# Routed experts on sorted blocks of 128 rows, in a four-stage transformer kernel

## The edit

The eight routed experts and the shared one are separated. For each row the kernel works out its place in a list per expert (a count by matmul), and GpSimd scatters the normalised row, with its number, into a table in device memory that a copy of 9.3 MB filled earlier. The lists are cut into 23 blocks of 128 rows, enough for any routing. For each block SyncE loads the rows from an address in a register; TensorE transposes them, multiplies by gate and up of the block's expert, picked by a register, transposes the hidden values and multiplies by the down weights, all on plain fp32 operands. GpSimd stores the result by the row's number; at the end both results of each row are read back and added with the row's weights. The shared expert is done in eight tiles of 128 rows, with three rounded terms as before. Several constants, loads and buffers are laid out anew for it. The diff, cut to its core:

```diff
+F2 = F // 2
+BLOCKS = 2 * T // P + E - 1
+SLOTS = 8 * T + (BLOCKS - 2 * T // P) * P
+ROW = DM + 1
+NXB = 6
+NYB = 3
...
-    for m, (ft, c) in enumerate(ORDER):
-        yield from at(END + m, m, "gate", "up", "cw", "down")
-        if c == 1 and ft + FIRST < FT:
-            yield from at(END + m, ft + FIRST, "w_split")
+    yield END + AT["m_blocks3"], "m_blocks", 0
+    for j in range(WCHUNKS):
+        yield END - 10 + 0.4 * j, "w_split", j
+    for b in range(B - 1):
+        yield END - 6.5 + 1.3 * b, "x_split", b
+    yield END + AT["x_split3"], "x_split", B - 1
+    for i in range(NT):
+        t = END + 0.72 * i + (0.1 if i >= NT - 2 else 0)
+        yield from at(t, i, "s_gu", "s_T", "s_down")
...
+            for c in range(8):
+                sp.dma_start(d["slots"][T * c:T * c + T, :], d["fill"][T * c:T * c + T, :]).then_inc(s["ld_fill"], 16)
+            sp.dma_start(d["slots"][8 * T:SLOTS, :], d["fill"][8 * T:SLOTS, :]).then_inc(s["ld_fill"], 16)
             sp.wait_ge(s["x2_done"], NT)
-            for i in range(FT):
-                if i >= 4:
-                    sp.wait_ge(s["wsplitL"], i - 3)
-                sp.dma_start(wr[i % 4], d["moe"][i]).then_inc(s[f"ld_moe{i % 4}"], 16)
+            sp.dma_start(eraw[:, 0:5632], d["gu"]).then_inc(s["ld_routed"], 16)
+            sp.dma_start(eraw[0:F2, 5632:7680], d["dn"][:, 0, :]).then_inc(s["ld_routed"], 16)
+            sp.wait_ge(s["piece_done"], 16 * B)
+            sp.dma_start(sraw[:, 2048:4224], d["sh"]).then_inc(s["ld_shared"], 16)
+            sp.dma_start(sraw[0:F2, 0:2048], d["dn"][:, 1, :]).then_inc(s["ld_shared"], 16)
+            sp.wait_ge(s["blocks_ready"], 2)
+            sp.wait_ge(s["scattered"], 16 * 2 * NT)
+            for k in range(BLOCKS):
+                row = sp.value_load(blocks[0:1, 8 + k:9 + k], min_val=0, max_val=SLOTS - P)
+                if k >= NXB:
+                    sp.wait_ge(s["b_xT"], k - NXB + 1)
+                    sp.wait_ge(s[f"stored{(k - NXB) % NYB}"], 16 * ((k - NXB) // NYB + 1))
+                sp.dma_start(xb[k % NXB], d["slots"][bass.ds(row, P), :]).then_inc(s[f"ld_xb{k % NXB}"], 16)
+            for j in range(NYB):
+                sp.wait_ge(s[f"stored{j}"], 16 * len(range(j, BLOCKS, NYB)))
+            sp.wait_ge(s["s_up"], NT)
+            for b in range(B):
+                sp.dma_start(both[:, 2 * b:2 * b + 2], d["by_slot"][2 * S * b:2 * S * b + 2 * S, :].rearrange("(i p s) c -> p i s c", i=2, s=2)
+                             ).then_inc(s[f"ld_both{b // 2}"], 16)
             for b in range(B):
                 sp.wait_ge(s["out_done"], 2 * b + 2)
-                sp.dma_start(d["out"][b].rearrange("(h p) c -> p h c", p=P), yo[b]).then_inc(s["ld_out"], 16)
+                sp.dma_start(d["out"][b].rearrange("(h p) c -> p h c", p=P), x[:, 2 * b:2 * b + 2, :]).then_inc(s["ld_out"], 16)
...
+            def m_rank(b):
+                pe.wait_ge(s["masked"], b + 1)
+                take(7, "place_done", b + 1)
+                for j in range(2):
+                    i = 2 * b + j
+                    pe.matmul(ps[:, 7, j * E:j * E + E], before[:, :], picked[:, i, :], start=True, stop=False)
+                    last = pe.matmul(ps[:, 7, j * E:j * E + E], ones[:, :], so_far[:, i, :], start=False, stop=True)
...
+                for z, name in enumerate(("s_gate", "s_up")):
+                    f_ = slice(FS * z, FS * z + FS)
+                    three(pe, ps[:, bank + z, 0:FS], [(xmH[:, k, t_], xmL[:, k, t_], shGH[k][:, f_], shGL[k][:, f_]) for k in range(2)]
+                          ).then_inc(s[name], 1)
...
+                for c, (c0, n) in enumerate(FSC):
+                    last = pe.transpose(ps[0:n, 4 + i % 2, c * P:c * P + P], hm[i % 2][:, c0:c0 + n], ident[:, :])
+                last.then_inc(s["hidT_done"], 1)
...
+                three(pe, ps[:, 6, 0:DM], [(shH[i % 2][0:n, c * P:c * P + P], shL[i % 2][0:n, c * P:c * P + P], shDH[0:n, c, :], shDL[0:n, c, :])
+                                           for c, (c0, n) in enumerate(FSC)]).then_inc(s["down_done"], 1)
+            def b_xT(k):
+                pe.wait_ge(s[f"ld_xb{k % NXB}"], 16 * (k // NXB + 1))
+                if k < 2:
+                    pe.wait_ge(s["mul_done"], NT)
+                else:
+                    pe.wait_ge(s["b_x"], k - 1)
+                for c in range(2):
+                    last = pe.transpose(ps[:, 2 + k % 2, c * P:c * P + P], xb[k % NXB][:, c * P:c * P + P], ident[:, :])
+                last.then_inc(s["b_xT"], 1)
+            def b_gu(k):
+                e = expert[k]
+                pe.wait_ge(s["b_x"], k + 1)
+                if k >= 2:
+                    pe.wait_ge(s["mul_done"], NT + k - 1)
+                for c in range(2):
+                    last = pe.matmul(ps[:, k % 2, 0:2 * F], bx[k % 2][:, c * P:c * P + P], GU[:, c, bass.ds(e, 1), :],
+                                     start=(c == 0), stop=(c == 1))
+                last.then_inc(s["b_gu"], 1)
+            def b_hT(k):
+                pe.wait_ge(s["mul_done"], NT + k + 1)
+                if k < 2:
+                    pe.wait_ge(s["hid_lo"], NT)
+                else:
+                    pe.wait_ge(s["hid_lo"], NT + k - 1)
+                for c in range(2):
+                    last = pe.transpose(ps[0:F2, 4 + k % 2, c * P:c * P + P], hm[k % 2][:, c * F2:c * F2 + F2], ident[:, :])
+                last.then_inc(s["hidT_done"], 1)
+            def b_down(k):
+                e = expert[k]
+                pe.wait_ge(s["hid_lo"], NT + k + 1)
+                if k == 0:
+                    pe.wait_ge(s["down_evac"], NT)
+                elif k == 1:
+                    pe.wait_ge(s["place_done"], B)
+                    pe.wait_ge(s["blocks_ready"], 1)
+                else:
+                    pe.wait_ge(s["down_evac"], NT + k - 1)
+                for c in range(2):
+                    last = pe.matmul(ps[:, 6 + k % 2, 0:DM], bh[k % 2][:, c * P:c * P + P], DN[c][:, bass.ds(e, 1), :],
+                                     start=(c == 0), stop=(c == 1))
                 last.then_inc(s["down_done"], 1)
...
+            pe.wait_ge(s["blocks_ready"], 2)
+            words = [pe.value_load(blocks[0:1, j:j + 1], min_val=0, max_val=2 ** 24 - 1) for j in range(3)]
+            expert = {}
+            pe.wait_ge(s["ld_routed"], 32)
+            pe.wait_ge(s["ld_shared"], 32)
+            for k in range(-2, BLOCKS + 1):
+                if k + 2 < BLOCKS:
+                    b_xT(k + 2)
+                if 0 <= k + 1 < BLOCKS:
+                    expert[k + 1] = pe.snap((words[(k + 1) // 8] >> (3 * ((k + 1) % 8))) & 7)
+                    b_gu(k + 1)
+                if 0 <= k < BLOCKS:
+                    b_hT(k)
+                if 0 <= k - 1:
+                    b_down(k - 1)
...
+            def b_xT_out(k):
+                act.wait_ge(s["b_xT"], k + 1)
+                if k == 0:
+                    act.wait_ge(s["sc_done"], 16 * B)
+                if k >= 2:
+                    act.wait_ge(s["b_gu"], k - 1)
+                act.copy(bx[k % 2], ps[:, 2 + k % 2, 0:DM]).then_inc(s["b_x"], 1)
+            def b_silu(k):
+                act.wait_ge(s["b_gu"], k + 1)
+                act.wait_ge(s["mul_done"], NT)
+                if k >= 2:
+                    act.wait_ge(s["mul_done"], NT + k - 1)
+                act.activation(sg[k % 2][:, 0:F], ps[:, k % 2, 0:F], ACT.Silu).then_inc(s["silu_done"], 1)
+            def b_y(k):
+                act.wait_ge(s["down_done"], NT + k + 1)
+                if k >= NYB:
+                    act.wait_ge(s[f"stored{k % NYB}"], 16 * (k // NYB))
+                act.copy(yb[k % NYB], ps[:, 6 + k % 2, 0:DM]).then_inc(s["down_evac"], 1)
...
+            def m_pos(b):
+                z = slice(2 * b, 2 * b + 2)
+                dve.wait_ge(s["rank_done"], b + 1)
+                link(dve.tensor_tensor(rank, ps[:, 7, 0:2 * E].rearrange("p (i e) -> p i e", i=2),
+                                       e1024[:, :].unsqueeze(1).to_broadcast([P, 2, E]), ALU.add))
+                link(dve.tensor_tensor(spot, mask, rank.unsqueeze(2).to_broadcast([P, 2, 2, E]), ALU.mult))
+                link(dve.tensor_reduce(placef, spot, AX.X, ALU.add))
+                dve.tensor_copy(place[:, z, :], placef).then_inc(s["place_done"], 1)
...
+            def b_mul(k):
+                dve.wait_ge(s["silu_done"], NT + k + 1)
+                if k >= 2:
+                    dve.wait_ge(s["hidT_done"], NT + k - 1)
+                else:
+                    dve.wait_ge(s["hidT_done"], NT)
+                dve.tensor_tensor(hm[k % 2][:, 0:F], ps[:, k % 2, F:2 * F], sg[k % 2][:, 0:F], ALU.mult).then_inc(s["mul_done"], 1)
+            def b_hT_out(k):
+                dve.wait_ge(s["hidT_done"], NT + k + 1)
+                if k >= 2:
+                    dve.wait_ge(s["down_done"], NT + k - 1)
+                dve.tensor_copy(bh[k % 2], ps[0:F2, 4 + k % 2, 0:DM]).then_inc(s["hid_lo"], 1)
...
```

(206 more changed lines are left out.)

268 lines of the change are left out of this document (113 added, 155 removed).

## What the kernel has to compute

```python
logits = x @ gate_weight.T
scores = softmax(logits); topk_w, topk_idx = top_k(scores, 2)
topk_w = topk_w / (sum(topk_w) + 1e-20)
cw = zeros((T, E)).at[arange(T)[:, None], topk_idx].add(topk_w)
g = silu(einsum('th,efh->tef', x, w_gate)) * einsum('th,efh->tef', x, w_up)
expert_out = einsum('tef,ehf->teh', g, w_down)
y = einsum('te,teh->th', cw, expert_out)
y = y + silu(x @ sw_gate.T) * (x @ sw_up.T) @ sw_down.T
x = x + tanh(g_ffn[1]) * y
```

## Where the time went without the edit

| | |
|---|---|
| median of 3 runs | 698.97 us (694.89 to 699.54) |
| profiled execution | 695.13 us, its span 693.0 us |
| TensorE busy (matmul / weight load) | 607.2 us (88%) / 455.2 us |
| VectorE, ScalarE, GpSimd busy | 498.6, 368.9, 407.1 us |
| chain that ended last | PE 44%, DVE 17%, issue 5%, ACT 2%, POOL 2% |
| in that chain, by line | gate/up and other split products L410 16%, expert down L745 6%, weight broadcast L731 1% |
| moved by DMA | 19.68 MB, mean 28 GB/s; 315 GB/s in the first of 40 slices |

### One profiled run, no edit

The page is one execution under the profiler, slowest core; times in us unless marked ns, Lnnn a source line. Parts: engine busy times, 40 slices in busy tenths (PEclk is TensorE's granted clock), DMA queues, the critical chain, the costliest instruction groups (busy, mean ns, idle before and its releaser), DMA issues.

```text
span 693.0 us, 9440 instructions
## 1 busy us (share of the span) xinstructions
PE 607.2 (88%) x2900; PEld 455.2 (66%) x2900; DVE 498.6 (72%) x1040; ACT 368.9 (53%) x769; POOL 407.1 (59%) x388
## 2 busy tenths in 40 slices
PE   4788779675886789989999899999999889999996
PEld 3443335433444568867878678788888667787785
DVE  4688989879995677868998689966876574444323
ACT  2987975584442763478434774455445453333331
POOL 1087878594675866867677776687865222222222
PEclk9999999998998899999999999999999999999999
DMA  8500011000010000000000000200000201110001
GB/s 315 237 2 0 0 61 62 0 0 0 1 31 1 1 1 1 1 0 1 1 1 2 0 1 1 91 2 0 2 1 0 68 24 46 46 45 24 1 0 61
DMA packets 8208, 19.68 MB, mean 28 GB/s; under 512 B 1432, under 2 KB 4888, under 8 KB 7264
## 3 DMA queue, kind: packets, MB, share of 16 engines
q1 hardware_dynamic: 8080, 18.73, 7.8%
q0 software_dynamic: 80, 0.36, 0.2%
HBM read 18.04 MB, written 1.05 MB: 28 GB/s over the span
## 4 chain that ended last, share of the span: by engine, by line
PE 44%; DVE 17%; issue 5%; ACT 2%; POOL 2%; POOLq 0%; DVEq 0%; ACTq 0%
PE ps L410 16%; PE ps L628 6%; PE ps L745 6%; PE ps L653 5%; PE ps L664 5%; DVE hs L1315 3%; PE ps L640 2%; DVE rr L1287 2%; PE ps L616 2%; PE ps L731 1%; ACT work L947 1%; DVE stage L1309 1%; DVE stage L1307 1%; DVE work L1331 1%; DVE rr L1290 1%
## 5 line engine op out<-in xcount | busy, mean ns | idle before, releaser
L947 ACT ACTIVATE work<-ps,hs,rq 128x256 f32<-128x256 f32 x128 | 71.1, 560 | 113.6 <-DVE hs L1320 111.3
L1482 POOL TENSOR_TENSOR work<-work,bcz 128x512 f32<-128x512 f32 x64 | 82.0, 1290 | 22.2 <-DVE work L1146 22.1
L1560 POOL TENSOR_TENSOR rK<-work,rK 128x512 fp32r<-128x512 f32 (+1 forms) x28 | 36.1, 1289 | 96.2 <-ACT rK L995 96.2
L483 PE MATMUL ps<-work,nwin 128*128 128x512 f32 x128 | 71.1, 639 | 12.8 <-DVE stage L1152 7.1
L410 PE MATMUL ps<-rA 128*128 128x512 f32 (+1 forms) x304 | 78.9, 393 | 1.1 <-DVE x L1336 1.1
L1549 POOL TENSOR_TENSOR work<-work,hs 128x512 f32<-128x512 f32 x64 | 66.8, 1044 | 17.0 <-DVE hs L1325 17.0
L1529 POOL TENSOR_TENSOR work<-work 128x512 f32<-128x512 f32 x60 | 62.5, 1043 | 22.6 <-ACT work L940 22.2
L1315 DVE TENSOR_REDUCE hs<-ps 128x2 f32<-128x512 f32 x64 | 44.0, 687 | 40.4 <-PE ps L628 40.0
L664 PE MATMUL ps<-G,work 128*128 128x256 f32 x256 | 68.1, 389 | 4.4 <-DVE work L1331 4.0
L628 PE MATMUL ps<-stage 128*128 128x256 f32 x256 | 66.6, 383 | 0.4 <-DVE work L1146 0.4
L653 PE MATMUL ps<-work,ctxn 128*128 128x256 f32 x256 | 66.9, 384 | 0.0
(11 more groups left out here) (236 smaller groups left out, 1398.7 us busy)
## 6 DMA issues: line engine op xcount, KB each, us to landing
bcz<-in_moe SPq DMA_DIRECT2D x14, 384.0 KB, 3.0
stage<-in_w SPq DMA_DIRECT2D x2, 1024.0 KB, 8.9
G<-in_Wo SPq DMA_DIRECT2D x1, 2048.0 KB, 13.5
x<-in_x SPq DMA_DIRECT2D x1, 1024.0 KB, 7.9
cstage<-in_Wk SPq DMA_DIRECT2D x1, 1024.0 KB, 4.7
work<-in_WvT SPq DMA_DIRECT2D x1, 1024.0 KB, 6.7
stage<-in_Wq SPq DMA_DIRECT2D x1, 1024.0 KB, 5.1
cstage<-in_Wq SPq DMA_DIRECT2D x1, 1024.0 KB, 5.2
```

The costliest lines, as they stand in the source:

```text
L483: pe.matmul(ps[:, Y_BANK, :], nwin[:, P - CH - CH * jj:2 * P - CH - CH * jj], hC[n % HC], start=(jj == 0), stop=(jj == JT - 1)).then_inc(s ...
L947: act.activation(Pb[n % 4][:, qt, :], ps[:, n % 2, qt * S:qt * S + S], ACT.Exp, bias=hs[:, n % 4, 2 + qt:3 + qt], scale=rq[:, (n // GRP) % ...
L1482: pool.tensor_tensor(hC[n % HC], hb[n % HB], Cs[hf], ALU.mult).then_inc(s["hc_done"], 1)
```

## Measured

Run time went up by 1.4%.

The kernel became slower: 707.22 us (704.42 to 711.41) against 698.30 us in the same runs, a ratio of 1.0141 with a 95% interval of 1.0075 to 1.0207. The profiled execution's span grew from 693.0 to 704.0 us, although TensorE does less.

What follows compares the result with a forecast made beforehand. TensorE was taken to bound the last stage. Some 5 us of head delay, 28 of shared tiles, 55 of blocks and a tail of 18 led to a span of about 659 us; the forecast was 660 us, 638 to 682.

Steps and rivals of the forecast that it cites:

- last head later than before: Among the attention heads: GpSimd's scatters may delay heads by some 5 us.
- eight shared tiles, with the last batch's routing: Shared expert after the heads: 3.5 us a tile, 28 us in all, with the last batch's routing and scatter hidden underneath.
- 23 blocks: Routed experts after the shared tiles: 2.4 us a block, 55 us, beginning near 580 and ending near 636 us.
- tail: After the last block: last store 4 us, 2 MB read-back 8, sums and output 6; 18 us against 8.
- The price of a plain fp32 product: In the blocks on TensorE: 0.215 us for 256 columns, giving 1.5 us a block and 34 us for 23 blocks.
- The reload of row buffers: In the blocks: reload waits for the store six blocks earlier, 7 us in roughly three beats; 2.4 us a block taken.
- The way to a slower kernel that was named: In the blocks: store, reload and register reads hardly overlap, near 4.5 us a block, about 708 us; slower 0.06.

## Looking back

### Why the prediction was wrong

The main cause of the slowdown is the list work of the first three batches, which the change puts between attention heads: with it left out, the heads took 312.4 us instead of 336.9 and the kernel 684.48 us, 1.8% below the kernel before the change instead of 1.4% above it. It is not the only thing that was large enough: with three more row buffers alone the kernel took 698.93 us, level with the kernel before.

The prediction was 660 us (638 to 682). Its terms and what they measured on the trace, in us:

| | predicted | measured |
|---|---|---|
| last head later than before | 5 | 24.3 |
| eight shared tiles, with the last batch's routing | 28 | 38.2 |
| 23 blocks | 55 | 68.3 |
| tail | 18 | 20.5 |

With the 552.7 us up to the last head before, the left column gives its span of 659 us and the right one the 704.0 measured. (A span 34 us shorter than the 693 before would make a median of some 665 us, 34 below 699, and not 660.) Point by point:

- "GpSimd's scatters in attention may delay heads by some 5 us." This is the step that failed most. The scatters alone did cost about that: with 12 of the 16 left out, those of the first three batches, the heads took 5.8 us less (331.1 us). But the loss was 25.4 us. The prediction priced only the new work on GpSimd and put the list arithmetic on VectorE and the counting on TensorE at nothing, without a reason. Each engine takes its steps in order, so a mask of 8 elements a row in front of a head's copy delays the head. Another 18.7 us came back (331.1 to 312.4) when arithmetic, counting and row copies were left out as well. Some 5 of these are no loss against the kernel before: its own routing steps, which the lists replaced, are gone with them. Measured at the 55th of 64 heads, before the shared expert's weights are split, the lists cost 21.0 us net, the scatters 8.5 of them (5.8 at the last head, as some was lost again at that splitting). Part of it is the clock: after TensorE's stop at 348 to 351 us the next three groups of products on the path ran at half clock, 6.1 us for what takes 3.1 elsewhere among the heads (the value product 1.91 us instead of 0.86), and the same came behind the other two routings. How the rest divides between arithmetic, counting and row copies was not measured by itself.

- The price of a plain fp32 product was half of the true one. The prediction took a record of 0.215 us for a product of 256 columns. The code of the value projection issues two products per head, and the profile counts four records: a product is two records and 0.43 us. The timeline of after (start us, us, engine, line, shapes, count) shows it in a block, with four records for the two gate/up products (L811) and as many for the two down products (L836); the transposes (L802 of the rows, L822 of the hidden values) are one record each, as taken:

```profile
621.88 1.35 PE L811 MATMUL ps<-eraw,stage 128*128 x4
623.07 0.38 PE L822 MATMUL ps<-ident,work 128*88 128x128 f32 x2
623.28 0.60 PE L836 MATMUL ps<-eraw,stage 88*128 x2
623.72 0.59 PE L836 MATMUL ps<-sraw,stage 88*128 x2
624.15 0.38 PE L802 MATMUL ps<-ident,work 128*128 128x128 f32 x2
624.37 1.35 PE L811 MATMUL ps<-eraw,stage 128*128 x4
```

  From one gate/up group to the next it is 2.49 us, not the 1.5 of the sum; 23 blocks need 57 us of TensorE, not 34. The Trainium skill, "FP8 and Floating Point Precision", section "TensorE Precision Notes", says that true fp32 makes four passes through the array. An estimate from it is 4 x 256 columns at 2.4 GHz, 0.427 us; the trace agrees with 0.43.

- The reload of row buffers was seen rightly as a limit, but the 2.4 us a block that the sum took for it lie below TensorE's own 2.49, and measured were 2.97 (68.3 us). TensorE's wait for the rows in the stage after the heads (line, releaser: us in total, times, longest) is 6.0 us of the difference to 57; the rest was not taken apart. With nine buffers instead of six, nothing else changed, this wait was gone, the blocks took some 60 us and the kernel 698.93 us:

```profile
PE ps L802 <- DMA work<-slots: 6.0, 5, 2.2
```

- "Eight shared tiles, 28 us", with the last batch's routing hidden under them: a tile does take 3.3 us of TensorE when it runs densely, but the stretch took 38.2 us. Two waits for the last batch's routing (1.75 and 2.48 us), a stretch at half clock behind the second (0.50 from 591 to 594 us), the routing's own products, and three waits at the end of the last tiles (1.43, 0.67 and 1.16 us) are the rest. The scatter and the first loads were hidden, as said: the first rows had landed at 603.3 us, and the blocks began at 615.2.

- The tail was said to be 18 us against 8; it was 20.5 against 4.2. The chain of waits of after (start us, us, what) has its links: the last store lands, the read-back lands, then sixteen sums of 0.5 us follow each other.

```profile
684.62 2.42 DMA by_slot<-work
...
687.55 4.72 DMA stage<-by_slot
...
692.29 0.50 DVE x L1624
```

- The way to a slower kernel that was named, blocks of 4.5 us without overlap, gave the right time of 708 us for a wrong reason: the blocks took 2.97 us, so they did overlap. That the number fits is luck.

The splitting of the shared expert's weights, on ScalarE and GpSimd, also stands among the heads. Moving it later took away a wait of 9.7 us for its load and gained nothing in the end (711.46 us): heads that came earlier by some 4 us were held up again where the splitting then stood, before the last, shorter heads. With neither lists nor split the heads took 306.9 us and the kernel 679.66 us.

### What to carry to other kernels

Work that is moved under another stage is free only where no step of that stage stands behind it in an engine's order: price each inserted step by the stop that it makes in the chain, on every engine and not only on the busiest, and add the products that run at the lower clock after TensorE has stood. Before a record of the profile is used as the price of an operation, count the records against the calls in the code. When a stage shrinks, look at what cannot shrink with it, here a read-back and a chain of sums, 16.3 us longer than the old end.

### What the runs showed of the hardware

The masks, by which VectorE marks a row's expert, are operations on 8 elements a row, and their times differ fourfold. The timeline of GpSimd in after, first at the first batch's masks and then at the third's:

```profile
346.17 1.04 POOL L1721 TENSOR_TENSOR work<-work,rv 128x512 f32<-128x512 f32 x1
347.17 1.04 POOL L1706 TENSOR_TENSOR work<-work 128x512 f32<-128x512 f32 x1
...
521.36 1.01 POOL L1717 TENSOR_TENSOR rv<-rr,nhalf 128x4 f32<-128x4 f32 x1 [1.99 <-DVE rr L1419]
```

In the chain of waits two of the four masks of the first batch begin at 346.15 and 347.27 us, take 1.09 and 0.97 us and end as the first two of these GpSimd operations do; the other two took 0.26 and 0.24 us, and so do all four in the last batch, where GpSimd is idle. But it is not any GpSimd operation: the four masks of the third batch begin at 521.40 to 522.20 us, under the power of 4 elements a row (L1717), and take 0.24 us each, while the two sums behind them, on 16 and 8 elements, run beside the next operations on 512 and take 1.07 and 0.97 us. The Trainium skill, "SBUF — State Buffer", section "Who interferes with whom", says that VectorE in a two-port mode, which tensor_scalar can enter, and GpSimd lock a shared pair of ports for a whole instruction, and the loser blocks. The trace agrees for the masks beside GpSimd operations on 512 elements, 0.97 to 1.09 us against 0.24 without, and not for those under the power, where nothing was held up for the instruction's 1.01 us; no run here shows why, and none took the GpSimd operations away to test it.
